# Two-layer graph and attention kernel: one-hots, router pooling, softmax sums and low parts in another order

## The chip, the cores and the metric

One core of a Trainium2 chip runs the kernel. The metric is the device time of the whole kernel in microseconds, as the median of several runs. Five engines work side by side, each through its own list of instructions: TensorE (PE, with PEld for the loading of its weights), VectorE (DVE), ScalarE (ACT), GpSimd (POOL) and SyncE (SP), which here only issues transfers. They wait for each other on semaphores.

## The reference

256 tokens of 512 features pass through two layers with a graph of 4096 edges. Cut to what matters:

```python
xn = layernorm(x)
x = x + gnn0(xn)            # dinv*(A + I)*dinv @ (xn @ W) + b, A from the edges, 0 or 1
      + linear_attention(xn)  # q, k = elu(.)+1; out = q (k^T v) / (q sum k), then @ Wp
xn = layernorm(x)
sel = argmax(relu(mean(xn) @ r_w1 + r_b1) @ r_w2 + r_b2)
x = x + gqa(xn, expert sel of 3)        # softmax attention, 8 heads of 64
xn = layernorm(x)
x = x + gated_messages(xn, edge_weight) # softmax of the edge weights by source, two segment sums, MLP
      + performer(xn)                   # exp features, linear attention
pooled = mean(x)                        # x itself, not normalised here
h = gelu(pooled @ router_w1.T + router_b1)
idx_s, idx_t = argmax of either half of (h @ router_w2.T + router_b2)
spatial  = attention(ln(x), expert idx_s of 4, q scaled by 64**-0.5)   # "sp"
temporal = xt + causal_attention(xt = ln(x), expert idx_t of 4)        # "tm"
x = x + cross_attention(spatial, temporal)                             # "cr"
x = x + gelu(ln(x) @ mlp_w1.T + mlp_b1) @ mlp_w2.T + mlp_b2            # 512 -> 2048 -> 512
```

The input of the last layer is itself a layer norm of the sum (the kernel calls it X3), so the kernel's second router pools normalised sums.

## The kernel before

Tokens are two tiles of 128 (`NT` = 2, index `t`), features four chunks of 128 (`DC` = 4, index `c`). Every product of fp32 values is made of three matmuls: each operand is split into a high part, rounded to the type that TensorE multiplies, and a low part, the difference. Weights come in quarters of 128x512 (256 KB): SP loads a quarter into a ring of slots (`wraw`), ACT rounds it to `wh` (line 1757, `weight_high`), and POOL subtracts to get `wl` (line 2047, `weight_low`), save for those quarters that `LOW_ON_VECTOR` (line 190) gives to DVE (line 1228). Of mix_k that is quarter 3, of ffn_k and sp_k all four. A semaphore counts highs and lows; PE waits for each quarter, multiplies the highs as soon as they are there (lines 624, 645) and adds the two products with lows behind (lines 565 to 578). Activations get high parts by ACT and low parts by DVE in the same way.

Each engine has one block, and the order in it is written out by hand. PE's order is at lines 926 to 1155, DVE's at 1428 to 1745; the blocks of ACT, POOL and SP begin at 1746, 2017 and 446. PSUM banks rotate by a list of jobs: `take` waits until the bank's former job was read, `filled` waits for PE, `stored` for the reading of it.

First stretch, to the adjacency product. PE turns the first norm (`xT0`), makes mix_v for both tiles (`both_tiles`, 616), mix_k, mix_q and gnn, with groups of edge counts between them. Those are products of one-hots that DVE writes: `target_hots`, `source_hots` with edge weights, and `plain_hots` (1211) for groups 6, 7 and 5, which only count edges. DVE also writes the sums of linear attention for each pair of heads side by side into the diagonal blocks of `KV` (`diagonals`, 1265), which the head products (793) wait for. After the last counts (`late_counts`) PE turns the count table (967), DVE adds the identity (1509), sums the degrees, POOL takes the power -1/2 of it, DVE scales, and the adjacency product starts (984). POOL adds two bias rows to X for two tiles each, four additions of 128x512 (2094 to 2099), and makes the lows of mix_p after them.

First route. PE turns the norm (`xT1`), sums over the tokens, and runs the router; DVE writes the index `ridx` (1324); SP waits for it, reads it and loads the fourth quarters of the chosen ffn expert and all that follows.

Each softmax attention (`attention`, 1338) works on eight heads. DVE inverts the sums of four heads at a time (1345) and copies each inverse over the 64 columns of its head (1346); PE waits for this `big` (900) before it turns the probability sums into the output's scale.

Second route. After per_o, the performer's projection, DVE takes statistics of the sums in PSUM (`ln_stats`, 1182), POOL the power -1/2 of the variance plus epsilon (2037), DVE writes the normalised tile XN (1187), ACT copies the same, and PE sums XN over the tokens against a column of ones (1112), one column per chunk. `pool_c`, the hidden layer, Gelu (1958, with the load of its table in front) and the logits follow, then `ridx` for sp and tm. `keep_warm(n)` is n matmuls that nobody uses.

`sp` scales its queries by 1/8 (`SCALE`) and writes them to Q, from which ACT takes the high and DVE the low part; the scores (852) need `QR` and `KR`, the keys with their low parts (1410). `spatial_low` (1326) writes the low parts of the spatial output for cr_q, in the two banks of `sp_o`.

## Time and profile before

| | before |
|---|---|
| median of 3 runs | 341.87 us (341.69 to 342.08) |
| profiled execution | 341.91 us, of which the span is 340.1 |
| granted TensorE clock over the span | 0.994 |
| PE busy | 321.3 us (94%), PEld 275.1 |
| DVE, ACT, POOL busy | 231.3, 195.5, 196.6 us |
| read from memory | 44.99 MB, 134 GB/s on average |

The span is the time from the first to the last recorded instruction. Busy is the time in which an engine had an instruction under way; waits are not in it. A row of the timeline gives start and duration in us, engine, line of the code, operation, result <- operands with their sizes, the count of instructions merged into the row, and in brackets how long the engine had been idle before and what it then waited for.

### The profile page before, as it was taken

The page shows a single profiled execution, that of the slowest core. Times are in us where ns is not written, and L with a number is a line of the kernel's source. Part 1 is how long each engine was busy: PE and PEld are TensorE (multiplying, and loading weights), DVE is VectorE, ACT ScalarE, POOL GpSimd, SP SyncE. Part 2 cuts the span into 40 slices and gives each one's busy share as a digit, 9 for nine tenths or more (in the row PEclk, how much of TensorE's full clock was granted, in tenths as well). Part 3 has the DMA queues.
Part 4 walks back from the last instruction along what each step waited for, and adds up shares of the span by engine and source line. Part 5 has one row for each costly group of instructions (what it writes and reads, how often), then busy time and mean ns, then how long its engine had stood idle before and what let it go on. Part 6 is the DMA issues. An engine that isn't in the chain of part 4 may idle for free. (4 is left out here: it accounts for less than half of the span.)

```text
span 340.1 us, 6449 instructions
## 1 busy us (share of the span) xinstructions
PE 321.3 (94%) x2223; PEld 275.1 (81%) x2223; DVE 231.3 (68%) x422; ACT 195.5 (57%) x464; POOL 196.6 (58%) x172
## 2 busy tenths in 40 slices
PE   7999989999989999999989799999999989999996
PEld 7789767699766899977888579878799857899884
DVE  4999997649696613586587786165528888999700
ACT  3898959446993433342467893466726783475300
POOL 4888740145991582600246997384676981679900
PEclk9999999999999999999989999999999999999999
DMA  7970570039994071000038998043133551000000
GB/s 230 350 295 1 129 251 1 2 116 291 387 336 142 29 182 44 27 2 0 0 113 264 364 392 305 25 144 135 71 135 113 196 170 64 31 3 1 2 31 31
DMA packets 25842, 45.93 MB, mean 135 GB/s; under 512 B 3794, under 2 KB 3794, under 8 KB 25810
## 3 DMA queue, kind: packets, MB, share of 16 engines
q1 hardware_dynamic: 25522, 45.47, 40.2%
q8 instruction: 18, 0.29, 0.4%
q14 instruction: 14, 0.11, 0.1%
q10 hardware_dynamic: 288, 0.05, 0.1%
HBM read 44.99 MB, written 0.52 MB: 134 GB/s over the span
## 5 line engine op out<-in xcount | busy, mean ns | idle before, releaser
L2047 POOL TENSOR_TENSOR wl<-wraw,wh 128x512 fp32r<-128x512 f32 x123 | 166.3, 1352 | 59.5 <-ACT wh L1757 48.3
L1757 ACT CAST wh<-wraw 128x512 fp32r<-128x512 f32 (+1 forms) x136 | 77.6, 623 | 20.6 <-PE bank L569 6.9
L578 PE MATMUL bank<-XT,wh 128*128 128x256 f32 x208 | 51.5, 286 | 1.4 <-issue 0.6
L578 PE MATMUL bank<-XT,wl 128*128 128x256 f32 x208 | 50.9, 283 | 0.0
L578 PEld LDWEIGHTS bank<-XT,wh 128*128 128x128 f32 x208 | 39.8, 191 | 2.8 <-issue 1.4
L578 PEld LDWEIGHTS bank<-XT,wl 128*128 128x128 f32 x208 | 39.8, 191 | 0.0
L2037 POOL TENSOR_TENSOR rstd<-ve,half 128x1 f32<-128x1 f32 x14 | 8.2, 589 | 46.9 <-DVE ve L1182 43.0
L1816 ACT ACTIVATE PR<-bank,nmax 128x256 f32<-128x256 f32 (+1 forms) x64 | 28.9, 468 | 6.0 <-DVE nmax L1356 3.1
L585 PE MATMUL bank<-XT,wh 128*128 128x256 f32 x208 | 28.7, 283 | 0.0
L585 PEld LDWEIGHTS bank<-XT,wh 128*128 128x128 f32 x208 | 26.6, 192 | 0.0
L565 PE MATMUL bank<-wh,XT 128*128 128x512 f32 x56 | 22.8, 408 | 1.5 <-POOL wl L2047 1.5
L1370 DVE COPY PT<-bank 128x512 f32<-128x512 f32 (+1 forms) x32 | 19.7, 646 | 5.0 <-PE bank L873 5.0
L565 PE MATMUL bank<-wl,XT 128*128 128x512 f32 x56 | 22.0, 393 | 0.0
L550 PE MATMUL bank<-ident 128*128 128x128 f32 x114 | 17.7, 313 | 1.7 <-POOL half L2067 1.7
L1228 DVE TENSOR_TENSOR wl<-wraw,wh 128x512 fp32r<-128x512 f32 x13 | 15.1, 1200 | 5.9 <-ACT wh L1757 5.9
L550 PEld LDWEIGHTS bank<-ident 128*128 128x128 f32 x114 | 16.6, 227 | 1.9 <-POOL half L2067 1.7
L1359 DVE TENSOR_REDUCE nmax<-bank 128x2 f32<-128x512 f32 x24 | 15.1, 682 | 3.1 <-PE bank L852 3.1
L887 PE MATMUL bank<-PT,V 128*64 128x256 f32 (+1 forms) x128 | 16.5, 378 | 0.1
L873 PE MATMUL bank<-ident,PR 128*128 128x128 f32 x120 | 16.3, 276 | 0.0
L569 PE MATMUL bank<-wh,XT 128*128 128x512 f32 x56 | 15.2, 392 | 0.0
L873 PEld LDWEIGHTS bank<-ident,PR 128*128 128x128 f32 x120 | 13.3, 141 | 1.6 <-ACT PR L1816 0.2
L565 PEld LDWEIGHTS bank<-wh,XT 128*128 128x128 f32 x56 | 10.5, 188 | 5.0 <-POOL wl L2047 2.8
(314 smaller groups left out, 717.4 us busy)
## 6 DMA issues: line engine op xcount, KB each, us to landing
wraw<-in_weights SPq DMA_DIRECT2D x88, 256.0 KB, 5.9
wraw<-in_sp_w SPq DMA_DIRECT2D x28, 256.0 KB, 4.6
wraw<-in_ffn_w SPq DMA_DIRECT2D x24, 256.0 KB, 6.6
wraw<-in_tm_w SPq DMA_DIRECT2D x16, 256.0 KB, 7.1
rslot<-in_rows SPq DMA_DIRECT2D x9, 256.0 KB, 6.4
X<-in_x SPq DMA_DIRECT2D x2, 256.0 KB, 3.2
router_w<-in_routers SPq DMA_DIRECT2D x1, 512.0 KB
out<-ZN SPq DMA_DIRECT2D x2, 256.0 KB, 2.0
```

The costliest lines, as they stand in the source:

```text
L550: mm(ps[:, 0:P], ident[:, :], ident[:, :], start=True, stop=True)
L565: mm(ps[:, :], src[0][:, c, token(t)], part, start=begin and c == i == 0, stop=False)
L569: last = mm(ps[:, :], src[1][:, c, token(t)], parts(quarter(w, c))[0], start=False, stop=c == DC - 1)
L578: mm(ps[:, f * N:(f + 1) * N], part[:, token(2 * (j % 2) + f)], src[0][:, c, :], start=begin, stop=False, skip_group_check=True)
L585: last = mm(ps[:, f * N:(f + 1) * N], parts(quarter(w, c))[0][:, token(2 * (j % 2) + f)], src[1][:, c, :], start=False, stop=c == DC - 1, ...
L873: last = transpose(ps[:, token(i)], PR[:, h % 4, q * N + k * P:q * N + (k + 1) * P], ident[:, :])
L887: last = mm(acc[p // 2][s, at + skip:at + N], V[:, t, p, s], PT[:, h % 4, t * N:(t + 1) * N - skip], start=at == t == 0, stop=at > 0 and t ...
L1228: v.tensor_tensor(lo, raw(k), hi.bitcast(F32), ALU.subtract).then_inc(low_done[1], 1)
L1370: v.tensor_copy(PT[:, h % 4, 0:w], bank(f"{name}.t{h}")[:, 0:w]).then_inc(read_of(f"{name}.t{h}"), 1)
L1757: s.copy(parts(k)[0], raw(k, choice)).then_inc(high_done, 1)
L1816: last = s.activation(PR[:, h % 4, t * N:t * N + keys], bank(f"{name}.s{h}")[:, t * N:t * N + keys], ACT.Exp, bias=nmax[:, h, t:t + 1], ac ...
L2047: g.tensor_tensor(lo, raw(k, choice), hi.bitcast(F32), ALU.subtract).then_inc(low_done[0], 1)
```

## The change

In ten places, each engine's order or one operation of it is altered:

1. DVE makes the lows of mix_k (now two quarters, 2 and 3) ahead of `target_hots(1)`; `diagonals` no longer stand behind `plain_hots(6)`; groups 6 and 7 come next, then the heads' outputs, then group 5. PE counts 6 and 7 ahead of `heads_to_features` and 5 behind. POOL makes the lows of mix_p first and adds the bias rows after the last plain one-hots.
2. `both_tiles` begins with two quarters for tile 0, before tile 1 is there.
3. The four pieces of `edge_sums(7)` are cut up and put between the steps of turn and router.
4. DVE makes the lows of the fourth quarters of ffn_q and sp_q too.
5. The spread of the inverted sums is a `tensor_reduce` with maximum over an axis of one element, and no longer a copy.
6. The second router pools the raw sums X (copied by ACT from PSUM right after the variance) against the column of factors `rstd`, and adds the product of -mean and factor, broadcast, by one more matmul per tile. An unused Gelu ahead of it loads the table. The eight warm matmuls in front are gone, the two between the tiles are four, and two more follow. XN is made from X in SBUF.
7. The queries of sp are not scaled; the scale sits in the weights and biases of sp_k. ACT and DVE take the parts of the query from PSUM, without Q in between.
8. SP reads the index of tm in front of the row of sp_v, and not in front of sp_k.
9. `spatial_low` runs in two halves, one ahead of tm's last head pair and one behind its probabilities.
10. The first matmuls of up need the first chunk only.

```diff
@@ -187,7 +187,8 @@
-LOW_ON_VECTOR = [4 * WEIGHTS.index(w) + c for w, cs in (("mix_v", (1, 3)), ("mix_k", (3,)), ("mix_q", (1, 3)), ("ffn_k", range(DC)),
+LOW_ON_VECTOR = [4 * WEIGHTS.index(w) + c for w, cs in (("mix_v", (1, 3)), ("mix_k", (2, 3)), ("mix_q", (1, 3)), ("ffn_q", (3,)), ("ffn_k", range(DC)),
+                                                        ("sp_q", (3,)),
                                                         ("sp_k", range(DC))) for c in cs]
@@ -502,8 +504,6 @@
                     index["sp"] = nc.sync.value_load(ridx[0:1, 2:3], min_val=0, max_val=K1 - 1)
-                if w == "sp_k":
-                    index["tm"] = nc.sync.value_load(ridx[0:1, 3:4], min_val=0, max_val=K1 - 1)
                 for name in ROW_BEFORE.get(w, []):
...
@@ -511,6 +511,7 @@
                 if w == "sp_v":
+                    index["tm"] = nc.sync.value_load(ridx[0:1, 3:4], min_val=0, max_val=K1 - 1)
                     load_row("sp_v")
@@ -617,13 +618,16 @@
                 pss = [take(f"{w}.{t}") for t in range(NT)]
-                for c in range(DC + LAG):
+                for t in range(NT):
+                    high_out(pe, f"xT0.{t}")
+                    for c in range(LAG):
+                        pe.wait_ge(high_done, quarter(w, c) + 1)
+                        mm(pss[t][:, :], src[0][:, c, token(t)], parts(quarter(w, c))[0], start=c == 0, stop=False)
+                for c in range(LAG, DC + LAG):
                     if c < DC:
...
                         for t in range(NT):
-                            mm(pss[t][:, :], src[0][:, c, token(t)], parts(quarter(w, c))[0], start=c == 0, stop=False)
-                    if c < LAG:
-                        continue
+                            mm(pss[t][:, :], src[0][:, c, token(t)], parts(quarter(w, c))[0], start=False, stop=False)
                     if c == LAG:
@@ -743,10 +755,9 @@
-            def late_counts():
-                ps = take("cnt.late")
-                for g in PLAIN_ORDER:
+            def late_counts(ps, gs):
...
+                    last.then_inc(full_of("cnt.late"), 1)
+            def edge_sums(g, cs, ts=range(NT)):
...
                 for c in cs:
-                    for t in range(NT):
+                    for t in ts:
                         src, end = h[:, c, 0, token(t)], g == SCALED_ORDER[-1] and c == EG - 1
@@ -957,8 +967,10 @@
             edge_group(4)
-            late_counts()
+            counts = take("cnt.late")
+            late_counts(counts, PLAIN_ORDER[:-1])
             heads_to_features("mix")
+            late_counts(counts, PLAIN_ORDER[-1:])
@@ -986,11 +998,16 @@
             edge_sums(6, range(EG))
-            to_features("xT1", XN, LN_FFN)
-            edge_sums(7, range(1))
+            turn_tile("xT1", XN, LN_FFN, 0)
+            edge_sums(7, range(1), range(1))
+            turn_tile("xT1", XN, LN_FFN, 1)
+            edge_sums(7, range(1), range(1, NT))
+            edge_sums(7, range(1, 2))
             router_hidden(0)
+            edge_sums(7, range(2, 3), range(1))
             router_logits(0)
-            edge_sums(7, range(1, EG))
+            edge_sums(7, range(2, 3), range(1, NT))
+            edge_sums(7, range(3, EG))
             edge_sums(5, range(EG))
@@ -1104,21 +1121,28 @@
-            keep_warm(8)
             sums = take("r1.sum")
-            for t in range(NT):
-                pe.wait_ge(ln_out, 2 * LN_X3 + t + 1)
+            def pool_tokens(t):
+                stored(pe, f"per_o.{t}")
+                pe.wait_ge(mean_scaled, t + 1)
                 for c in range(DC):
-                    last = mm(sums[:, c:c + 1], XN[:, t, token(c)], V[:, 0, 0, P:P + 1], start=t == c == 0,
-                              stop=t == NT - 1, skip_group_check=True)
-                if t == 0:
-                    keep_warm(2)
-            last.then_inc(full_of("r1.sum"), 1)
+                    mm(sums[:, c:c + 1], X[:, t, token(c)], rstd[:, t:t + 1], start=t == c == 0, stop=False,
+                       skip_group_check=True)
+                return mm(sums[:, 0:DC], V[:, 0, 0, P:P + 1].broadcast_to([P, P]),
+                          pool_t[:, t, 0:1].broadcast_to([P, DC]), start=False, stop=t == NT - 1, skip_group_check=True)
+            pool_tokens(0)
+            keep_warm(4)
+            pool_tokens(1).then_inc(full_of("r1.sum"), 1)
+            keep_warm(2)
+            router_hidden(1)
+            pe.wait_ge(ln_out, 2 * LN_X3 + NT)
             turned = [take(f"xT3.{j}") for j in range(2)]
             turn_chunks("xT3", turned, ZN, LN_Z, 0)
-            router_hidden(1)
+            router_logits(1)
             turn_chunks("xT3", turned, ZN, LN_Z, 1)
-            router_logits(1)
             keep_warm(8)
@@ -1343,8 +1370,9 @@
                     link(v.reciprocal(rprob[:, :, hs].rearrange("p t h -> p h t"), psum_[:, hs, :]))
-                    v.tensor_copy(spread(j).rearrange("p t (h n) -> p t h n", n=64),
-                                  rprob[:, :, hs].unsqueeze(3).broadcast_to([P, NT, 4, 64])).then_inc(sums_inverted, 1)
+                    v.tensor_reduce(spread(j).rearrange("p t (h n) -> p t h n", n=64),
+                                    rprob[:, :, hs].unsqueeze(3).broadcast_to([P, NT, 4, 64]).unsqueeze(4), AX.X, ALU.max)\
+                        .then_inc(sums_inverted, 1)
@@ -1448,8 +1476,8 @@
             target_hots(0)
+            weight_low("mix_k")
             target_hots(1)
-            weight_low("mix_k")
             source_hots(1)
...
@@ -1480,14 +1508,14 @@
                 elu_out(2 + j, qphi_m[:, 2 * j:2 * j + 2, :].rearrange("p c n -> p (c n)"))
-            plain_hots(6)
             source_hots(4)
...
             diagonals("mix")
-            for g in PLAIN_ORDER[1:]:
+            for g in PLAIN_ORDER[:-1]:
                 plain_hots(g)
...
                 linear_out("mix", t)
+            plain_hots(PLAIN_ORDER[-1])
@@ -1538,6 +1566,8 @@
                 turned_low("xT1", XT, t)
+            dve.wait_ge(route_ready, 1)
+            weight_low("ffn_q", v.value_load(ridx[0:1, 0:1], min_val=0, max_val=K0 - 1))
             weight_low("ffn_k")
...
-            for t in range(NT):
-                ln_apply(LN_X3, t, bank(f"per_o.{t}")[:, :].unsqueeze(1).broadcast_to([P, NT, D]), XN)
-                normed_variance(t)
+            filled(dve, "per_o.0")
+            ln_stats(LN_X3, 0, sums_of(0))
+            pooled_mean(0)
+            stored(dve, "per_o.0")
+            ln_apply(LN_X3, 0, X, XN)
+            filled(dve, "per_o.1")
+            ln_stats(LN_X3, 1, sums_of(1))
+            normed_variance(0)
+            pooled_mean(1)
+            stored(dve, "per_o.1")
+            ln_apply(LN_X3, 1, X, XN)
+            normed_variance(1)
             for t in range(NT):
                 dve.wait_ge(ln_rstd, 2 * LN_Z + t + 1)
-                v.tensor_scalar(ZN[:, t, :], XN[:, t, :], rstd[:, t:t + 1], None, ALU.mult).then_inc(ln_out, 1)
+                v.tensor_scalar(ZN[:, t, :], XN[:, t, :], rstd[:, NT + t:NT + t + 1], None, ALU.mult).then_inc(ln_out, 1)
             route(1, K1, 2, lambda: scale_shift("xT3.1", xsf, 1, "ns_w", "ns_b").then_inc(full_form, 1))
@@ -1668,14 +1712,22 @@
+            dve.wait_ge(route_ready, 2)
+            weight_low("sp_q", v.value_load(ridx[0:1, 2:3], min_val=0, max_val=K1 - 1))
             weight_low("sp_k")
...
             dve.wait_ge(scol_loaded, 16)
-            for j in range(2):
-                scaled_query(f"sp_q.{j}", j, lambda c: scol[:, c:c + 1])
-            for j in range(2):
-                query_low("sp", j)
+            v.tensor_scalar(scol[:, DC:2 * DC], scol[:, DC:2 * DC], SCALE, None, ALU.mult).then_inc(key_bias, 1)
+            dve.wait_ge(key_bias, 1)
+            for j in range(2):
+                job = f"sp_q.{j}"
+                dve.wait_ge(q_high, 2 * SPLIT_SCORES.index("sp") + j + 1)
+                for f in range(2):
+                    c = 2 * j + f
+                    last = v.scalar_tensor_tensor(QR[1][:, c, :], bank(job)[:, f * N:(f + 1) * N], scol[:, c:c + 1],
+                                                  QR[0][:, c, :].bitcast(F32), ALU.add, ALU.subtract)
+                last.then_inc(read_of(job), 1)
             for j in range(2):
@@ -1687,7 +1739,7 @@
             value_row(0, "tm_v")
-            attention("tm", lambda: value_row(1, "tm_v"), behind_probs=spatial_low)
+            attention("tm", lambda: value_row(1, "tm_v"), lambda: spatial_low(0), lambda: spatial_low(1))
             for j in range(2):
@@ -1754,7 +1806,8 @@
                     filled(act, LAST_JOB[WEIGHTS[i - SPLIT]])
-                s.copy(parts(k)[0], raw(k, choice)).then_inc(high_done, 1)
+                scale = SCALE if WEIGHTS[i] == "sp_k" else 1.0
+                s.activation(parts(k)[0], raw(k, choice), ACT.Copy, scale=scale).then_inc(high_done, 1)
@@ -1852,9 +1907,13 @@
-            def query_high(name):
+            def query_high(name, bias=None):
                 for j in range(2):
+                    if bias:
+                        filled(act, f"{name}_q.{j}")
+                        shifted(f"{name}_q.{j}", QR[0], bias, j).then_inc(q_high, 1)
+                        continue
                     stored(act, f"{name}_q.{j}")
@@ -1949,8 +2008,10 @@
             turned_high("per.oT", OT)
-            for t in range(NT):
-                act.wait_ge(ln_out, 2 * LN_X3 + t + 1)
+            act.wait_ge(params_loaded, 16 * 7)
+            s.activation(hid_c[:, :], column("r1_b1"), ACT.Gelu)
@@ -1973,9 +2034,10 @@
             weight_high("sp_v")
-            query_high("sp")
+            act.wait_ge(scol_loaded, 16)
+            query_high("sp", lambda c: scol[:, c:c + 1])
             weight_high("tm_q")
-            act.wait_ge(scol_loaded, 16)
+            act.wait_ge(key_bias, 1)
             key_high("sp", lambda c: scol[:, DC + c:DC + c + 1])
@@ -2091,6 +2155,8 @@
             assert made[0] == ALL_CONSTS
+            weight_low("mix_p")
+            pool.wait_ge(hots_plain, len(PLAIN_ORDER))
             for i, name in enumerate(("gnn", "mix_p")):
...
@@ -2098,8 +2164,6 @@
-            pool.wait_ge(hots_plain, 1)
-            weight_low("mix_p")
             pool.wait_ge(deg_ready, 1)
```

## Rows read from the trace of the kernel before

**Rows 1.** Page, part 1: busy time, share of the span, instructions.
```profile
PE 321.3 (94%) x2223; PEld 275.1 (81%) x2223; DVE 231.3 (68%) x422; ACT 195.5 (57%) x464; POOL 196.6 (58%) x172
```
**Rows 2.** Waits of PE: line, waited for, us in total, times, longest.
```profile
PE bank L900 <- DVE big L1346: 2.0, 4, 0.9
```
**Rows 3.** Timeline from the start to the adjacency product.
```profile
9.76 1.63 PE L624 MATMUL bank<-wh,XT 128*128 128x512 f32 x6
...
16.95 0.50 PE L565 MATMUL bank<-wh,XT 128*128 128x512 f32 x1 [0.58 <-POOL wl L2047]
...
38.35 2.56 DVE L1217 TENSOR_SCALAR PR<-iota,edge_f 128x256 bf16<-128x256 bf16 x8
...
43.91 1.36 PE L793 MATMUL bank<-KV,Q 128*128 128x130 f32 x10 [1.71 <-DVE KV L1274]
...
43.88 3.50 DVE L1217 TENSOR_SCALAR PT<-iota,edge_f 128x256 bf16<-128x256 bf16 x7
...
47.30 1.64 DVE L1217 TENSOR_SCALAR hot<-iota,edge_f 128x256 bf16<-128x256 bf16 x8
...
53.70 0.60 PE L967 MATMUL bank<-ident,XN 128*128 128x128 f32 x4
...
55.13 0.49 DVE L1509 TENSOR_TENSOR XN<-XN,ident 128x128 f32<-128x128 f32 x2
...
57.92 0.70 PE L984 MATMUL bank<-ZN,XN 128*128 128x512 f32 x1
```
**Rows 4.** Timeline of the first route and of ffn_k.
```profile
70.38 0.14 DVE L1324 TENSOR_SCALAR ridx<-r 1x1 int32<-1x1 f32 x1
...
80.89 0.39 PE L578 MATMUL bank<-XT,wh 128*128 128x256 f32 x1 [0.37 <-DVE wl L1228]
```
**Rows 5.** Timeline around the first attention: a reduction, POOL's lows, the spreads.
```profile
81.53 0.69 DVE L1547 TENSOR_REDUCE rowsum<-att 128x2 f32<-128x512 f32 x1
...
98.05 5.39 POOL L2047 TENSOR_TENSOR wl<-wraw,wh 128x512 fp32r<-128x512 f32 x4
...
99.31 0.20 DVE L1345 RECIPROCAL rprob<-psum_ 128x8 f32<-128x8 f32 x1
...
99.54 1.41 DVE L1346 COPY big<-rprob 128x512 f32<-128x512 f32 x1
...
102.97 0.75 DVE L1346 COPY big<-rprob 128x512 f32<-128x512 f32 x1
```
**Rows 6.** Timeline of the second route, up to the first scores of sp.
```profile
166.49 0.95 PE L1112 MATMUL bank<-V,XN 128*128 128x1 f32 x8
...
167.66 1.28 ACT L1958 ACT_TABLE_LOAD   x1
...
168.96 0.26 ACT L1958 ACTIVATE hid_c<-bank,col 128x1 f32<-128x1 f32 x1
...
187.78 2.59 ACT L1757 CAST wh<-wraw 128x512 fp32r<-128x512 f32 x4 [1.47 <-DMA wraw<-in_tm_w]
...
192.07 1.10 PE L852 MATMUL bank<-KR,QR 64*128 64x256 f32 x14 [1.67 <-DVE KR L1410]
```
**Rows 7.** Windows: length, busy PE, PEld, DVE, ACT, POOL, clock, DMA share, GB/s.
```profile
163.00:173.00 10.00, 9.68 (x71) 8.94 (x69) 7.10 (x24) 6.35 (x12) 1.73 (x3) 0.83 0.00 0
```
**Rows 8.** Timeline at the ends of tm's and cr's attention.
```profile
240.82 0.43 DVE L1346 COPY big<-rprob 128x512 f32<-128x512 f32 x1
...
241.63 1.65 DVE L1333 SCALAR_TENSOR_TENSOR XT<-bank,scol,XT 128x256 fp32r<-128x256 f32 x4
...
243.38 0.36 PE L578 MATMUL bank<-XT,wh 128*128 128x256 f32 x1 [0.62 <-issue]
...
274.39 1.01 DVE L1346 COPY big<-rprob 128x512 f32<-128x512 f32 x1
...
277.43 0.92 DVE L1346 COPY big<-rprob 128x512 f32<-128x512 f32 x1
```
**Rows 9.** Timeline at the start of up.
```profile
291.24 0.36 PE L578 MATMUL bank<-XT,wh 128*128 128x256 f32 x1 [0.42 <-ACT XT L1837]
```

73 lines of the change are left out of this document (46 added, 27 removed).

## The prediction, made before the changed kernel ran

> **What bounds the kernel now.** I read the page's busy line first: TensorE (PE) is at matmuls for 321.3 of 340.1 us [rows 1], so only its waits, some 19 us, can be won without taking matmuls away, and this change takes hardly any away. Second, the list of what PE waited for, longest in total first: the spread copies (`big`), four times, 2.0 us [rows 2]. The other waits are single ones, so I went on to the timeline of all engines in each stretch that an edit touches, and asked there: what released PE, what chain had led to that, and what would be late next. Everywhere else PE is back to back, and a shift simply passes through. The profiled execution took 341.91 us with a span of 340.1; the median of the runs is 341.87. I sum against 341.91; the 0.04 between them is nothing here.
>
> **A fact used throughout.** A VectorE (DVE) operation whose operands all lie in SBUF waits for the GpSimd (POOL) tensor_tensor in progress. The one-hots show it: eight small tensor_scalar take 1.64 us when POOL is idle, and seven take 3.50 when POOL computes low parts [rows 3]. DVE operations that read a PSUM bank keep their time.
>
> **Start to the adjacency product (gain 1.5).**
> (a) PE's first matmul on `XT` starts at 9.76, when ACT has just cast the second tile [rows 3]; half of the first two quarters now needs the first tile only: 0 to 0.2, I take 0.2.
> (b) At 16.95 PE was idle 0.58 for POOL's third `mix_k` low [rows 3]. With that one on DVE, ahead of `target_hots(1)`, POOL's queue is one shorter; with the refill of the pipeline I count 0.8. DVE gets 0.9 more work, and has it back before the exponentials of `mix_k` (it waited for ACT there). With (a), PE arrives at the end of edge group 3 1.0 us earlier.
> (c) The diagonals stood behind `plain_hots(6)` (2.56) and source hots; PE was idle 1.71 at 43.91 for them [rows 3]. Without the 2.56 they are done near 41.1, and PE, free near 41.0, starts at 41.3: 2.6 earlier than 43.91. The low parts of `mix_p` now run before POOL's bias additions, which wait for the last one-hots, so groups 6 and 7 cost 1.64 each and are ready before PE has finished edge group 4. Heads go ahead of the last count group; PE then waits for group 5 about as long as it waited for the second tile's heads before. PE starts `mix_p` 2.6 to 2.7 earlier.
> (d) Here some is given back. From the turn of the count table (53.70) to the first adjacency matmul (57.92) a chain of DVE and POOL takes 4.2 us, and PE only just fills it with `mix_p` [rows 3]. The turn moves to 51.0. The chain's DVE part is behind by 0.3 (casts and counts still run), and two of its operations, the identity additions (0.49 for both), have two SBUF operands. POOL's four bias additions now start near 48.2, when the last one-hots are there, and four such operations take 5.39 [rows 5]: they end near 53.65, where the identity additions would have started at 52.8. So 0.9 more is lost: the product starts near 56.4, 1.5 earlier, with 2.4 if they don't collide and 0.4 if POOL ends 1 us later.
>
> **First route (gain 0).** The pieces of edge sums fill PE's waits at the turn, the router and its logits, so that PE reaches `ffn_q` up to 0.7 earlier within the stretch (the small waits that I add up there; ridx at 70.38, and the load and first cast behind it, allow no more). But PE then meets the low of the fourth `ffn_k` quarter at 80.89, where it already waited 0.37; the load of it was issued only after ridx, and that chain (10.5 us from ridx at 70.38) doesn't get shorter [rows 4]. What PE gains before, it waits here. It can't gain where the last link stays, so 0. The fourth `ffn_q` low on DVE frees POOL by one operation, but PE is not waiting for that last. Bounds: 0 to 1.1, if the transfer of that quarter is quicker.
>
> **Sums spread by a maximum (gain 0.75 + 0.6 − 0.2).** The copy took 1.41 in the first attention while POOL was busy without a pause, and 1.01 and 0.92 in the last; beside an idle POOL it took 0.43 [rows 5, 8]. A tensor_reduce of 128x512 from SBUF took 0.69 [rows 5], but with two outputs, not 512; a reciprocal (one SBUF input) ran in 0.20 inside POOL's block [rows 5]. I take 0.69, not held. Bounds: 0.43 and, if held like the copy, 1.41. First attention: 1.41 − 0.69 = 0.72, and of the second's 0.75 − 0.69 half, as PE's work on the values hides a part: 0.75. Last: (1.01 − 0.69) + (0.92 − 0.69) = 0.55, with 0.05 of the casts behind: 0.6. In `sp` and `tm` the second copy ran uncontended, and PE started right behind it: each loses 0.26 (`tm`'s is in the sum below), so −0.2 for `sp`.
> The Trainium skill (VectorE: DVE Perf Modes, The perf-mode tier table) says that tensor_reduce has only the 1x mode where an fp32 tensor_copy in SBUF has 2x, and the Trainium skill (GPSIMD Engine Reference, Key points) that contention is with 2-port modes and two SBUF inputs. The 0.69 against 0.43 and the reciprocal agree; a reduce that starts under a running POOL operation is in no row here.
>
> **Second route (gain 1.8).** Before, the chain is: statistics, POOL's factor, the second tile normalised by DVE, the pooling matmuls (from 166.49, 0.95), `pool_c`, hidden layer, `hid_c` at 168.96 [rows 6]. Now the pooling matmuls take the raw sums and the factor: one pass of DVE over a tile leaves the chain (0.8, estimated from the 0.69 of the reduction over as many elements [rows 5] and the two links around it), and a one-column operation takes its place (about 0.25, as `hid_c`'s 0.26). The first tile's pooling and the wait behind it leave the chain too, the second's grows by one matmul: together another 0.7 to 0.8. I take 1.35 for `hid_c`, and as much for ridx. The table load that a dummy Gelu takes forward (1.28, from 167.66) ended 0.02 before `hid_c` started [rows 6], while the hidden layer had ended shortly before: worth 0.1 to 0.2, included. The next load (Exp) stays where it is.
> The Trainium skill (ScalarE: Activation LUTs, What ACT_TABLE_LOAD costs) adds a drain, some 2.66 us a switch: by that the sum would have 1.2 more. Rows 6 show `hid_c` 0.02 behind the load, so I leave it out.
> Then SP: one index load leaves the front of the stream of transfers (0.55, an estimate from how far apart transfers are issued with and without such a load; no row shows it alone), so `sp_k` is issued 1.35 + 0.55 = 1.9 earlier. Of PE's waits here the last, 1.67 at 192.07, decides: the first scores need `KR` lows, these the key highs, these the four `tm_q` casts in front, and these wait for a transfer (ACT idle 1.47 before 187.78) [rows 6]. The transfer queue is the limit, so it all moves by about 1.9; I take 1.8. All that PE wins before 192.07 (fourth `sp_q` low by DVE, no scaled `Q` copies) is hidden by this. Bounds: 1.0 (the moved index load holds `tm_q`: 1.35, less the DVE's index load) and 2.4.
> A cover that goes: eight warm matmuls. In 163 to 173 the granted clock was already 0.83 on average [rows 7], that is a stretch at 1.2 GHz, and it fell in warm matmuls where it cost nothing. With less on PE there it may fall later; up to 1.7 on dense matmuls, of which the wait at the scores hides 1 to 2. I take 0.
>
> **`tm` into `cr_q` (gain 0.35).** PE was idle 0.62 at 243.38 (listed as issue): `cr_q` takes the banks of `sp_o`, and the last of DVE's four reads of them ends as it starts (241.63 + 1.65 = 243.28) [rows 8]. Two of these move into a DVE pause. 0.8 less in front of the bank's release, 0.26 more for the spread: PE is then bound by its own values, 0.35.
>
> **MLP (gain 0.45).** `up` starts at 291.24, idle 0.42 for the second of two activations; the first is now enough [rows 9]. 0.3 to 0.5, since PE then has work for the second's time.
>
> **Sum.** 1.5 + 0 + 0.75 − 0.2 + 0.6 + 1.8 + 0.35 + 0.45 = 5.25; 341.91 − 5.25 = 336.66, so 336.7 us.
>
> **Rivals.**
> A. The first stretch gives nearly all back: POOL's additions end a microsecond later or are stretched by DVE, and with the second route at its low end: 1.1 + 0.8 less, 338.6. For: the chain was just covered before. Against: the additions start early. 18%.
> B. The maximum is held by POOL like the copy: 1.35 less, and 0.2 of `sp` stays: 338.1. Against: reciprocal. 10%.
> C. The first route's transfer is quicker and its 0.7 to 1.1 stays, or the additions miss the identity step: 335.6. For: between issue and cast nothing but the transfer. 17%.
> D. Slower. The maximum pays for each of its 512 windows of one element. Six of the eight spreads are on PE's path, with copies of 1.41, 0.75, 1.01, 0.92 and twice 0.43, mean 0.83; the other gains are 5.25 − 1.15, and 0.26 that `tm` gets back, 4.36. So from 0.83 + 4.36/6 = 1.55 us an operation the kernel gets slower; at 2.2 it is 341.91 + 6 × 1.37 − 4.36 = 345.8. No row has more than a few outputs. 4%.
> E. The change doesn't do what it says: the clock falls in dense matmuls behind the second route and again later, or waits only move: 340.0 to 341.9. 4%.
> The forecast, 335.9 to 337.7, has 47%. The range 334.9 to 339.2 leaves out D, most of E and the ends of A and C. What a measurement can tell from no change is about 0.2%. Faster 0.93, same 0.03, slower 0.04.
>
> **What would show it.** L1346's successor at 0.65 to 0.75 in every attention, also inside POOL's block (B, D otherwise). No PE wait for `KV` over 0.5; a new wait at the adjacency product behind `deg` (A: over 1.5 us, C: none), and POOL's additions at 48 to 54. `ffn_q` early but the wait at `ffn_k` grown from 0.37 to about 1.1. ridx of the second route some 1.3 closer to the last `per_o` matmul, and still a wait of over 1 us before the first `sp` scores. Wrong would make it above all a transfer stream with other latencies and a spread far from 0.69.

## The result and the profile after

| | before | after |
|---|---|---|
| median of 20 runs each | 341.70 us | 337.41 us (336.37 to 341.63) |
| ratio after / before | | 0.988 (95% interval 0.986 to 0.990) |
| profiled execution | 341.91 us, span 340.1 | 337.46 us, span 335.7 |

The changed kernel is 1.2% faster: 4.3 us by the medians, 4.4 by the two profiled spans, where 5.2 was forecast. The busy line of the changed kernel, which answers to [rows 1]:

```profile
PE 320.8 (96%) x2219; PEld 273.9 (82%) x2219; DVE 225.1 (67%) x426; ACT 196.7 (59%) x467; POOL 192.2 (57%) x169
```

PE has four matmuls less and 0.5 us less work, so 3.9 of the 4.4 are waits that are gone. What PE still waits for, from the same view as [rows 2] (line, waited for, us in total, times, longest):

```profile
PE bank L649 <- ACT wh L1810: 2.3, 2, 2.1
...
PE bank L864 <- DVE KR L1438: 1.5, 1, 1.5
PE bank L579 <- DVE wl L1256: 1.1, 1, 1.1
...
PE bank L996 <- DVE XN L1542: 0.9, 1, 0.9
PE bank L912 <- DVE big L1373: 0.7, 3, 0.4
```

The waits for `big` fell from 2.0 to 0.7, those for `KV` and the third mix_k low are gone in this profile. New are the wait at the adjacency product (L996) and 0.7 more at ffn_k (L579), both as the prediction said; the key lows (L864) are still waited for. The longest wait now, 2.1 us (L649), is for the first cast of sp_q behind the second route; it was 1.0 before. It is no loss of its own: sp_q starts 1.77 to 1.79 us behind ridx in both kernels, and PE, done earlier, waits longer for it.

To see where the time came from I cut the span at seven instructions (called marks below) that both kernels have. The timeline of the changed kernel:

```profile
57.03 3.27 PE L996 MATMUL bank<-ZN,XN 128*128 128x512 f32 x7 [0.85 <-DVE XN L1542]
...
87.48 1.69 PE L864 MATMUL bank<-KR,QR 64*128 64x256 f32 x24
...
139.18 0.38 PE L1076 MATMUL bank<-ident,big 128*128 128x128 f32 x2
...
169.42 0.16 DVE L1352 TENSOR_SCALAR ridx<-r 1x2 int32<-1x2 f32 x1
...
188.76 1.46 PE L864 MATMUL bank<-KR,QR 64*128 64x256 f32 x20 [1.52 <-DVE KR L1438]
...
260.09 1.69 PE L864 MATMUL bank<-KR,QR 64*128 64x256 f32 x24
...
284.61 0.63 PE L729 MATMUL bank<-ident,ZN 128*128 128x128 f32 x4 [0.68 <-DVE ZN L1211]
```

And those of the kernel before that stand in no group (57.92 and 192.07 are in [rows 3] and [rows 6]):

```profile
88.70 1.58 PE L852 MATMUL bank<-KR,QR 64*128 64x256 f32 x21
...
140.92 0.38 PE L1059 MATMUL bank<-ident,big 128*128 128x128 f32 x2
...
172.14 0.16 DVE L1324 TENSOR_SCALAR ridx<-r 1x2 int32<-1x2 f32 x1
...
263.56 1.70 PE L852 MATMUL bank<-KR,QR 64*128 64x256 f32 x24
...
288.60 0.63 PE L717 MATMUL bank<-ident,ZN 128*128 128x128 f32 x4 [0.68 <-DVE ZN L1187]
```

The differences of these starts, taken section by section, with a second profile of the changed kernel (the first experiment) beside them:

| section | forecast | after | second profile |
|---|---|---|---|
| start to adjacency product | -1.5 | -0.89 | -1.38 |
| to the first ffn scores (first route) | 0 | -0.33 | -0.67 |
| ffn attention, to the performer | -0.75 | -0.52 | -0.81 |
| to ridx of the second route | -1.35 | -0.98 | -0.77 |
| ridx to the first sp scores | -0.45 | -0.59 | -0.77 |
| sp and tm, to the cr scores | -0.15 | -0.16 | -0.16 |
| cr attention, to its end | -0.6 | -0.52 | -0.51 |
| MLP | -0.45 | -0.42 | -0.43 |
| sum | -5.25 | -4.41 | -5.50 |

The last three sections agree to 0.01 between the two profiles. The five before them differ by 0.2 to 0.5 each with nothing changed. A verdict on one section's 0.3 us needs more than one profile, and the experiments are read in that way: by the distance between two such marks, not by the span.

### The profile page after: what moved, and what is told of

It is laid out like the page before. It is cut to its first block and busy times, and to the rows that moved or that the text cites. A ratio compares the mean times of both kernels' runs of the same rounds, so it can differ in the third digit from the quotient of the medians.

```text
span 335.7 us, 6455 instructions
## 1 busy us (share of the span) xinstructions
PE 320.8 (96%) x2219; PEld 273.9 (82%) x2219; DVE 225.1 (67%) x426; ACT 196.7 (59%) x467; POOL 192.2 (57%) x169
## 5 line engine op out<-in xcount | busy, mean ns | idle before, releaser
L2111 POOL TENSOR_TENSOR wl<-wraw,wh 128x512 fp32r<-128x512 f32 x120 | 162.1, 1351 | 60.8 <-ACT wh L1810 51.5
L1810 ACT ACTIVATE wh<-wraw 128x512 fp32r<-128x512 f32 (+1 forms) x136 | 78.4, 629 | 18.2 <-PE bank L570 6.9
L579 PE MATMUL bank<-XT,wh 128*128 128x256 f32 x208 | 51.8, 287 | 1.1 <-DVE wl L1256 1.1
L579 PE MATMUL bank<-XT,wl 128*128 128x256 f32 x208 | 51.0, 283 | 0.0
L579 PEld LDWEIGHTS bank<-XT,wh 128*128 128x128 f32 x208 | 39.8, 191 | 2.7 <-DVE wl L1256 1.3
L579 PEld LDWEIGHTS bank<-XT,wl 128*128 128x128 f32 x208 | 39.8, 191 | 0.0
L551 PE MATMUL bank<-ident 128*128 128x128 f32 x106 | 16.3, 310 | 1.7 <-POOL half L2131 1.7
L551 PEld LDWEIGHTS bank<-ident 128*128 128x128 f32 x106 | 15.2, 223 | 1.8 <-POOL half L2131 1.7
L1256 DVE TENSOR_TENSOR wl<-wraw,wh 128x512 fp32r<-128x512 f32 x12 | 12.4, 1069 | 3.7 <-ACT wh L1810 3.7
```

Source lines behind the costliest of these rows:

```text
L551: mm(ps[:, 0:P], ident[:, :], ident[:, :], start=True, stop=True)
L579: mm(ps[:, f * N:(f + 1) * N], part[:, token(2 * (j % 2) + f)], src[0][:, c, :], start=begin, stop=False, skip_group_check=True)
L1810: s.activation(parts(k)[0], raw(k, choice), ACT.Copy, scale=scale).then_inc(high_done, 1)
L2111: g.tensor_tensor(lo, raw(k, choice), hi.bitcast(F32), ALU.subtract).then_inc(low_done[0], 1)
```

## The experiments

Times "from ridx to the scores" below are from the start of the second route's ridx to the first sp scores: 19.93 before, 19.34 after.

The experiments ran on three chips, and there the kernel before took 342.3 to 342.7 us, for 341.70 in the result. So a median of theirs is not to be held against 337.41; the ratio to the kernel before on the same chip is, and the changed kernel's is 0.988 (0.986 to 0.990). Of the intervals below only those of part 1 alone and of the two kernels with the three added edits lie clear of that. The others, 0.988 for the copies, 0.989 for the old pooling, 0.987 without biases, 0.985 for the early addition, 0.982 for the key highs and 0.990 without the Gelu, each with an interval of 0.004 to 0.007 to either side, do not tell the edit from no edit; for these the marks are all the evidence there is, with one profile each. The kernels for tm's index (337.57) and for the low parts (338.01) were executed only once.

**The same kernel again.** No edit.

> The changed kernel itself, profiled once more. Two things differed between profiles of this stretch without any edit that could explain it: where the granted clock falls to half in the second route (not at all in the changed kernel's profile, for 3.4 or 6.8 us in seven of the others), and single transfers that SyncE took 0.9 to 1.4 us to issue. Theory: the clock falls during or right behind the router's small matmuls at a different place in each execution, and what it costs depends on what it hits: from nothing (warm matmuls) to 1.5 us (the chain to ridx). Then this profile shows a fall somewhere in 163 to 176, and from the second tile's output to ridx it is 0 to 1.5 us longer than in the first profile. Rival: the changed kernel holds the clock: 1.00 throughout again, and the same lengths to 0.2.

Median 338.24 (336.38 to 341.75), ratio 0.991 (0.987 to 0.994), span 334.6. The window from 163 to 170, columns as in [rows 7], of the first profile of the changed kernel, and then of the second:

```profile
163.00:170.00 7.00, 5.92 (x52) 5.36 (x50) 4.64 (x19) 3.99 (x10) 1.43 (x3) 1.00 0.00 0
```
```profile
163.00:170.00 7.00, 6.59 (x44) 6.19 (x43) 4.63 (x17) 4.37 (x10) 0.65 (x1) 0.76 0.00 0
```

The granted clock was 1.00 in one and 0.76 in the other: half speed (1.2 GHz) for 3.4 us from 165.8 on, in the midst of the router's small matmuls. From the performer's mark to ridx it is 30.45 for 30.24, so this fall cost 0.2. The theory holds: the fall belongs to no edit. It shows in the run times too: of this kernel's 27 executions the 8 with a clock of 0.990 or less over the span took 338.9 to 341.8 us, the 19 others 336.4 to 338.4.

**Copies again.**

```diff
-                    v.tensor_reduce(spread(j)..., rprob....unsqueeze(4), AX.X, ALU.max)
+                    v.tensor_copy(spread(j)..., rprob...)
```

> The changed kernel with the spread of the inverted sums as a copy again (part 5 undone). Theory: a copy between two SBUF tiles waits for the GpSimd tensor_tensor under way, the maximum does not. Then the copies of the first and the last attention take 0.75 to 1.4 us again, those of sp and tm 0.43, PE's wait for `big` grows from 0.7 to about 2.0 us in total, and the span from 335.7 to 336.6 (+0.9 = 0.75 + 0.6 - 0.2 - 0.26). Rival: the copies were long only because of where they fell in GpSimd's queue, and now fall elsewhere: at most +0.3.

Median 338.39, span 336.4. The first attention, the maximum (changed kernel) and then the copy:

```profile
94.15 8.07 POOL L2111 TENSOR_TENSOR wl<-wraw,wh 128x512 fp32r<-128x512 f32 x6
98.37 0.20 DVE L1372 RECIPROCAL rprob<-psum_ 128x8 f32<-128x8 f32 x1
98.60 0.69 DVE L1373 TENSOR_REDUCE big<-rprob 128x512 f32<-128x512 f32 x1
```
```profile
97.87 4.05 POOL L2110 TENSOR_TENSOR wl<-wraw,wh 128x512 fp32r<-128x512 f32 x3
98.04 0.20 DVE L1372 RECIPROCAL rprob<-psum_ 128x8 f32<-128x8 f32 x1
98.27 1.16 DVE L1373 COPY big<-rprob 128x512 f32<-128x512 f32 x1
...
101.45 0.76 DVE L1373 COPY big<-rprob 128x512 f32<-128x512 f32 x1
```

The maximum starts inside a block of POOL's low parts and takes 0.69, as it does in all eight places; the copy takes 1.16 and 0.76 there, 1.03 and 0.90 in the last attention. Marks against the changed kernel: first attention +0.56 (+0.85 against its second profile), last +0.53, sp and tm together -0.49. So the maximum is worth 0.6 to 0.9 net here, with the 0.9 expected at the upper end; a copy's price depends on where in POOL's operation it falls (1.41 before, 1.16 now). In sp and tm the first copy was held too (1.39 and 1.19 us), and PE did not wait for it; what counts there is the second, 0.43 for 0.69.

**No bias additions.** The biases of the graph and of mix_p are left out of X.

```diff
...
-                    g.tensor_tensor(X[:, t, :], X[:, t, :], row(name), ALU.add).then_inc(biases_added, 1)
...
```

> The changed kernel without the four additions of two bias rows to X on GpSimd (the graph and mix_p biases are left out). Theory of the prediction: these additions hold VectorE's two identity additions (1.24 us for both, against 0.49 in the kernel before), so the adjacency product starts 0.75 earlier, at 56.3, PE's wait in front of it falls from 0.85 to 0.1, and the span from 335.7 to 335.0. Rival: the chain is late because VectorE writes two low parts of 0.65 each between the count table and the identity additions: the wait stays above 0.6 and the span within 0.2.

Changed kernel, then this one:

```profile
48.99 5.40 POOL L2164 TENSOR_TENSOR X<-X,rslot 128x512 f32<-128x512 f32 x4 [9.29 <-issue]
...
53.49 1.24 DVE L1537 TENSOR_TENSOR XN<-XN,ident 128x128 f32<-128x128 f32 x2
```
```profile
53.40 0.49 DVE L1537 TENSOR_TENSOR XN<-XN,ident 128x128 f32<-128x128 f32 x2
...
56.19 1.98 PE L996 MATMUL bank<-ZN,XN 128*128 128x512 f32 x4
```

The identity additions take 0.49 again, and the product starts without a wait, 0.84 earlier. That is the collision of step (d), shown. The span fell by 1.8, a microsecond more than this explains; what lies beyond is in front of the ffn scores and between ridx and the sp scores (18.63 for 19.34), where profiles differ anyway.

**One addition early.** The first of the four behind group 7, three behind group 5.

```diff
-            pool.wait_ge(hots_plain, len(PLAIN_ORDER))
+            pool.wait_ge(hots_plain, len(PLAIN_ORDER) - 1)
...
+                    if i == t == 0:
+                        pool.wait_ge(hots_plain, len(PLAIN_ORDER))
```

> The changed kernel with the first of GpSimd's four bias additions behind plain group 7, the other three behind group 5 as before. Without any of them the wait in front of the adjacency product was gone (0.85 us). Theory (they hold the two identity additions): the last addition ends 1.35 earlier, near 53.0 and ahead of the identity additions, which take 0.5 again; the product starts 0.75 earlier, the wait is under 0.2, span 335.0. Rival: the early addition holds the one-hots of group 5 by as much: the wait at the counts grows from 0.42 to 1.1 and nothing is won.

```profile
45.09 1.28 POOL L2164 TENSOR_TENSOR X<-X,rslot 128x512 f32<-128x512 f32 x1 [5.41 <-issue]
...
48.89 1.05 PE L765 MATMUL bank<-hot 128*128 128x256 bf16 x8 [0.43 <-DVE hot L1241]
49.34 4.04 POOL L2164 TENSOR_TENSOR X<-X,rslot 128x512 f32<-128x512 f32 x3 [2.97 <-DVE hot L1241]
...
53.47 0.50 DVE L1537 TENSOR_TENSOR XN<-XN,ident 128x128 f32<-128x128 f32 x2
...
56.27 1.98 PE L996 MATMUL bank<-ZN,XN 128*128 128x512 f32 x4
```

All 0.75 us are won, and the wait for group 5 stays at 0.43. One distance shows this without the scatter of the loads: from the first head product to the adjacency product it is 15.03 to 15.06 us in the nine profiles with four late additions, and 14.31 or 14.32 in the four without them or with one early. The span did not show it (336.2, median 337.95), because this profile met the clock's fall at its worst place, for 6.8 us from 163.4. The window from 163 to 170 and the hidden layer of the router, whose eight matmuls took 0.95 in the changed kernel:

```profile
163.00:170.00 7.00, 7.00 (x37) 6.63 (x38) 2.78 (x11) 3.62 (x9) 0.65 (x1) 0.53 0.00 0
```
```profile
164.41 1.71 PE L831 MATMUL bank<-pool_c,router_w 128*128 128x1 f32 x8
```

From the performer's mark to ridx it took 32.41 for 30.24: 2.2 us for one fall of the clock on a chain.

**Part 1 alone.** The kernel before with item 1 of the change and the third mix_k low on DVE.

> The kernel before with part 1 alone (order of one-hots, diagonals, low parts and GpSimd's additions in the first stretch, third mix_k low by VectorE). Theory: this is all that moves the adjacency product: it starts at 56.5 to 57.2 for 57.92, PE's waits for `KV` (1.71) and for the third mix_k low are gone, a wait of 0.8 in front of the product is new; what follows keeps its length, and the span is 339.1 to 339.4 for 340.1. Rival: what is won is lost again at ffn_k, whose last quarter lands no earlier: span 339.9 or more.

Median 340.23, ratio 0.994 (0.991 to 0.997), span 338.8: 1.3 less.

```profile
52.77 1.23 DVE L1511 TENSOR_TENSOR XN<-XN,ident 128x128 f32<-128x128 f32 x2
...
56.30 1.99 PE L986 MATMUL bank<-ZN,XN 128*128 128x512 f32 x4 [0.84 <-DVE XN L1516]
```

The product starts 1.62 earlier, with the collision in it (1.23); the head products start at 41.25, 2.66 earlier. The rival loses: only 0.29 of it is gone again at the first ffn scores, and a part of that may be the clock, which fell in this profile alone in the first route too (3.4 us from 67.0).

**Pooling as before.** Part 6 undone, all else as changed.

```diff
-                    mm(sums[:, c:c + 1], X[:, t, token(c)], rstd[:, t:t + 1], ...)
+                    last = mm(sums[:, c:c + 1], XN[:, t, token(c)], V[:, 0, 0, P:P + 1], ...)
...
-            s.activation(hid_c[:, :], column("r1_b1"), ACT.Gelu)
...
```

> The changed kernel with the second router's pooling as before (part 6 undone: normalised tile pooled, warm matmuls and the place of the table load as before). Theory: from the last per_o matmul's end to hid_c it is 4.8 us in the changed kernel and 5.9 in the kernel before; with the old pooling 5.9 again, ridx 1.0 later, the last transfers of tm_q 1.0 later, the first sp scores 1.0 later, span 336.7. Rival: the order of casts and the transfers already under way set the scores, the route's index does not: span +0.3 at most.

Median 338.50, span 335.3, which looks as if the new pooling brought nothing. The marks say otherwise. From the performer's mark to ridx it took 31.86 us for 30.24, of which a fall of the clock over the hidden layer is a part (1.54 for its eight matmuls, 0.6 more). So some 1.0 is the pooling's, as expected. Part_1's profile says the same without a fall on that way: with the second route of the kernel before it took 31.22, 0.98 more. But from ridx to the scores it took only 18.05, 1.3 less than in the changed kernel. SP's queue tells why, changed kernel and then this one (start, us, the issues merged into the row):

```profile
174.23 1.85 SPq L484 DMA_DIRECT2D wraw<-in_sp_w  x2
```
```profile
175.12 0.90 SPq L484 DMA_DIRECT2D wraw<-in_sp_w  x2
```

Two issues took 1.85 us in the one and 0.90 in the other: a single one of the pair took 1.29 instead of 0.34. Over the profiles of kernels with the casts in this order, the distance from ridx to the scores follows that one issue: 18.05 with none slow, 18.63 to 19.16 with one of 0.9, 19.31 to 19.93 with one of 1.3 to 1.4.

**tm's index in front of sp_k.**

```diff
+                if w == "sp_k":
+                    index["tm"] = nc.sync.value_load(ridx[0:1, 3:4], min_val=0, max_val=K1 - 1)
...
                 if w == "sp_v":
-                    index["tm"] = nc.sync.value_load(ridx[0:1, 3:4], min_val=0, max_val=K1 - 1)
```

> The changed kernel with SyncE reading tm's index in front of sp_k again (part 8 undone). Theory of the prediction: the load of the index, 0.55 us, delays every transfer behind the route. From ridx to the issue of sp_k's first free quarter 0.55 more (1.0 in the changed kernel), and from ridx to the first scores 0.55 more, unless one of the single slow issues (1.0 to 1.4 us for 0.34), of which the changed kernel's profile has one here and the kernel without biases none, changes that by 1.0. Rival: the transfers catch up behind it, as the same load then is missing in front of sp_v: scores at most 0.2 later.

The first four issues behind the route, changed kernel and then this one:

```profile
170.41 2.73 SPq L484 DMA_DIRECT2D wraw<-in_sp_w  x4
```
```profile
171.47 2.50 SPq L484 DMA_DIRECT2D wraw<-in_sp_w  x4
```

They begin 0.99 behind ridx there and 1.52 here, as expected, but from ridx to the scores it takes 18.91, with a slow issue of 0.93: in the middle of its class (18.63 to 19.16). No loss shows. Four such issues in a row need 2.1 us; in 2.73 SP also waited for a free slot ahead of the fourth, and a part of that wait the index load covers (2.50). With the next issue, of sp's columns, the 0.5 is caught up, 4.23 behind ridx in the one and 4.22 in the other:

```profile
173.65 0.33 SPq L511 DMA_DIRECT2D scol<-in_sp_cols  x1
```
```profile
174.16 0.33 SPq L513 DMA_DIRECT2D scol<-in_sp_cols  x1
```

There is more to see in these rows. The scores wait for the quarters of tm_q, and in front of those the index load stands in either order. Less what the slow issue took too long, the first of them is issued 8.1 us behind ridx with the load in front of sp_k (this kernel and the one before) and 8.7 with the load in front of sp_v (changed kernel): the edit made that transfer 0.6 later, and in the start of the scores no trace of it shows.

**Key highs ahead of the casts.**

```diff
-            weight_high("tm_q")
             act.wait_ge(key_bias, 1)
             key_high("sp", lambda c: scol[:, DC + c:DC + c + 1])
+            weight_high("tm_q")
```

> The changed kernel with one order altered on ScalarE: the high parts of sp's keys ahead of the four tm_q casts. Theory of the prediction: PE's wait of 1.5 us in front of the sp scores is for key lows, these for key highs, and these stand behind casts that wait for transfers. Then the wait goes, the scores start at 187.3 to 187.5 for 188.76, and the span is 334.4 to 334.9 (a part is given back where the first exponentials stand behind eight casts). Rival: VectorE's queue (the query's low parts until 184.4) or the transfers hold the scores anyway: span within 0.3 of 335.7.

Median 336.44, span 334.9, ridx to the scores 17.70 for 19.34:

```profile
184.78 0.84 ACT L1892 ACTIVATE KR<-bank,scol 128x256 fp32r<-128x256 f32 x2 [0.67 <-PE bank L586]
185.51 4.53 ACT L1810 ACTIVATE wh<-wraw 128x512 fp32r<-128x512 f32 x8
...
187.42 1.70 PE L864 MATMUL bank<-KR,QR 64*128 64x256 f32 x24
...
193.44 0.83 PE L864 MATMUL bank<-KR,QR 64*128 64x256 f32 x9 [0.51 <-ACT PR L1869]
```

PE starts the scores without a wait, and ACT now waits for PE. 0.56 is given back by the cr scores, for the most part at 193.44, where the probabilities stand behind eight casts: 1.1 us net. The slow issue was there in both (1.30 and 1.29), and key_first had a fall of the clock in sp_q besides (3.4 us from 172.6) that the changed kernel had not, so the 1.64 is rather too little. So it was ACT's order that tied the scores to tm_q's transfers. The other profiles say how tightly: in all eleven with the casts first, the scores start 2.32 or 2.33 us behind the start of the fourth tm_q cast, be that early or late.

**The three together, and with more warm matmuls.** `best` adds to key_first the early addition and the copy in sp and tm; `best_warm` has `keep_warm(16)` for 8 in front of sp_q.

```diff
+                    if name in ("sp", "tm"):
+                        v.tensor_copy(...).then_inc(sums_inverted, 1)
+                        return
...
-            keep_warm(8)
+            keep_warm(16)
             routed_halves("sp_q", ...)
```

> The changed kernel with three more edits: sp's key highs ahead of the tm_q casts on ScalarE, one bias addition early on GpSimd, and the spread as a copy in sp and tm, where GpSimd is idle or the copy took 0.43, but as a maximum in the first and the last attention. By the theories behind each, from the changed kernel's 335.7: 1.1 + 0.75 + 0.45 less, span 333.4, and a median some 2.3 below the changed kernel's. Rival: the gains overlap or a copy is held again: 334.5 or more.

> The three added edits, and 16 warm matmuls for 8 in front of sp_q, where PE was idle for 2.1 us and the clock fell right behind it in two of these kernels' profiles (171.6 to 175 at half the clock). Theory: with PE busy there, the clock does not fall at sp_q, the dense matmuls there keep their pace, and the scores start 0 to 1 us earlier: span 333.1 to 334.1, and fewer executions over 337. Rival: the fall comes from the small matmuls before and only moves: no difference.

best: median 335.89, ratio 0.979 (0.974 to 0.984), span 334.1, 0.7 more than expected. The product starts at 56.48 without a wait and the scores 17.69 behind ridx; but 1.2 more than in the changed kernel lies between there and the cr scores, though the copies save 0.5: two waits of PE for probabilities, 0.29 and 0.86, as ACT's tm_q and tm_k casts, which stand in front of them, now each wait for their transfer. best_warm: median 336.57, ratio 0.982 (0.979 to 0.985), beside 0.991 (0.987 to 0.994) for the changed kernel on the same chip. The intervals do not touch, so these three edits are a gain; the warm matmuls are not shown to be one. In its profile the clock fell at 164.99 for 6.8 us and not at sp_q. Since the place differs between executions of one kernel, one profile does not say whether the warm matmuls moved it; of six executions two took over 337 us, for one of six of best, so the fewer slow ones that were expected are not there either. The span was 336.4 for the 333.1 to 334.1 expected: 2.2 us went to the fall before ridx, and PE waited 2.0 for the last ffn_k low, for 1.1 in the changed kernel. From ridx to the scores it took 17.00 for best's 17.69. PE has next to no wait there in either, and from the start of sp_q to the scores it needed 14.87 us in best_warm and 15.91 in best, whose clock fell for 3.4 us from 171.3: so a fall costs some 1.0 us there once the scores wait for nothing else.

**Without the early Gelu.**

```diff
-            s.activation(hid_c[:, :], column("r1_b1"), ACT.Gelu)
```

> The changed kernel without the unused Gelu that loads the table ahead. By the rows of before: the load (1.28) then starts behind pool_c and ends 0.15 later than the hidden layer, so from pool_c to hid_c it is 1.45 to 1.50 us for 1.34, and the span within 0.2 of the changed kernel's. The Trainium skill (ScalarE: Activation LUTs, What ACT_TABLE_LOAD costs) adds a drain, 2.66 us in all: by that it would be 2.8 us from pool_c to hid_c, and 1.5 more of span.

```profile
164.22 0.16 ACT L2015 COPY pool_c<-bank 128x4 f32<-128x4 f32 x1 [1.69 <-PE bank L1133]
164.41 1.28 ACT L2017 ACT_TABLE_LOAD   x1
...
165.70 0.26 ACT L2017 ACTIVATE hid_c<-bank,col 128x1 f32<-128x1 f32 x1
```

From pool_c to hid_c 1.48 us, 1.34 with it: so 0.14 is what the early load wins. Median 337.77, span 335.2. The drain that the Trainium skill states (ScalarE: Activation LUTs, What ACT_TABLE_LOAD costs) does not show: `hid_c` starts 0.01 behind the load.

**Low parts back to GpSimd.**

```diff
-("ffn_q", (3,)), ... ("sp_q", (3,)),
```

> The changed kernel with the fourth low parts of ffn_q and sp_q on GpSimd again (part 4 undone). Theory of the prediction: nothing, since PE waits behind each for something later (the last ffn_k quarter; the key lows of sp). From ridx to the first scores of ffn and of sp the times stay within 0.3, PE has a wait for GpSimd's low part of up to 0.8 in sp_q, as before, and the wait for the key lows is shorter by it. Rival: GpSimd, one operation later in each, hands on its delay to the scores: 0.5 to 1.3 us later.

From the adjacency product to the ffn scores 30.14 (30.45 and 30.11 in the changed kernel's two profiles): nothing. In sp_q PE waits 0.94 for POOL and at the key lows 1.91 for 1.52, so it was not traded; ridx to the scores is 19.73 with a slow issue of 1.29, 0.39 above the changed kernel with the same. The 0.39 is not the low part's. The fourth tm_q cast waited for its transfer:

```profile
186.96 0.63 ACT L1805 ACTIVATE wh<-wraw 128x512 fp32r<-128x512 f32 x1 [0.67 <-DMA wraw<-in_tm_w]
```

It starts 17.41 us behind ridx, for 17.01 in the changed kernel, where it followed the third with a gap of 0.05, and the scores stand 2.32 us behind it here too. So part 4 is worth nothing at either place, as forecast.

## Why the prediction was right, and where not

**Right, and shown by a run of its own.** The mechanisms of the first stretch: the diagonals (2.6 forecast, 2.66 in part_1), group 5's wait (0.5 forecast, 0.42), and the collision that gives 0.75 back (0.72 by the distance from the head products). In part_1 the adjacency product came 1.62 earlier, for 1.5. The maximum at 0.69 everywhere, beside a busy GpSimd as beside an idle one; the Trainium skill (VectorE: DVE Perf Modes, The perf-mode tier table) gives tensor_reduce the 1x mode only, and the trace agrees in that it took more than the uncontended copy's 0.43. The last three sections, to 0.08 each. That ffn_k would take what was won in front of it: the wait of 0.37 [rows 4] grew to 1.10 in the first profile, and from ridx to its end it took 10.47 us for 10.51; in the second, PE waited 0.64 for a low part of ffn_v instead.

**Mis-sized.** The first stretch, 1.5. Eight profiles (the changed kernel's two and six experiments that leave this stretch alone) have the product 0.23 to 1.38 us earlier than the 57.92 of the kernel before, 0.85 on average, and none reaches part_1's 1.62. What spreads them is the landing of the first weights, for which the forecast had no term: ACT waited 0.2 to 1.8 us for a quarter that it cast between 11.4 and 12.7 us (10.8 in part_1), the later that cast, as a rule the later the head products, at 41.50 to 42.66 for part_1's 41.25, and in eight of the twelve profiles PE again waited 0.25 to 0.69 for `KV`. For example, without the Gelu, an edit far behind:

```profile
42.19 2.03 PE L805 MATMUL bank<-KV,Q 128*128 128x130 f32 x16 [0.67 <-DVE KV L1302]
```

The kernel before has one profile here, and no run takes part 2 alone, so how much of the 0.85 is chance, and whether part 2 has a share in the lateness, stays open. In the changed kernel's first profile everything was late from the start (ACT cast the first tile at 8.85, for 8.28 before). Term (a) is seen at its own place, where PE's first matmul on `XT` starts 0.2 us before ACT has finished the second tile, and no longer behind it; at the product nothing of it is left.

The first route: 0 forecast, 0.33 and 0.67 found. Its part up to ridx is 12.46 us in both kernels. Behind it, PE's waits for a low part of ffn_v differ from profile to profile (0.25 before, none and 0.64 after), which I had left out, and the rest goes with the transfer. The second route: 1.35 forecast for `hid_c` and for ridx. From the variance of the second tile to `pool_c` it took 2.47 us for 3.42, and from there to `hid_c` 1.34 for 1.48: 1.1 in all, of which 0.98 are left at ridx. The early table load is within its 0.1 to 0.2; it is the pooling, 0.95 for some 1.2, that was priced too high. The ffn attention: 0.52 in the first profile, 0.81 in the second, for 0.75.

So the sum came out near (4.4 in one profile, 5.5 in the other, for 5.25) in part because errors cancel: less than forecast in the first stretch and to ridx, and some in the first route, where none was forecast. That is luck.

Parts 2, 3, 7, 9 and 10 had no run of their own; for them only the sums of their sections stand.

**Wrong step.** "One index load leaves the front of the stream", 0.55. tm_index shows nothing of it, as far as one profile can. The load stood beside a wait for a ring slot, and where the edit put it, it still stands in front of tm_q. That this section still came out near the forecast is no merit of the step: with the slow issue it moves by more than the step was worth, and part_1, whose second route is that of the kernel before, has 19.54 for its 19.93. The conclusion drawn from it, that the transfers alone set the scores, was half of the truth: they did so through the order of ACT's casts, which key_first undid.

"A fact used throughout" is wider than what the runs bear out: copies, tensor_scalars and tensor_tensors with all operands in SBUF were held by GpSimd's operation, the reciprocal (0.20) and the maximum (0.69) were not. The forecast used it for the first kind only and left the price of the maximum open between 0.43 and 1.41.

**Rivals.** A's collision came, but no larger than in the forecast. B and D fall by the 0.69 (B's sum gives 338.0, not 338.1). Of C, a part is there: 0.3 to 0.7 of the first route stayed. E named the fall of the clock and priced it as rare and 0 in the forecast: it is in 10 of the 12 experiments' profiles in this stretch. Where it begins in front of ridx it costs 0.2 to 2.2 us. Where it begins behind, the wait for the transfers hides it (no_gelu's 19.38 beside 19.34), and only the kernels with the key highs first pay for it, 1.0 in best. It was in the profile before too [rows 7], where it began behind `hid_c`. This, and not a term of the sum, is most of what spreads the runs over 5 us.

## What to carry to other kernels

Before costing a stall, ask what stands in the queue of the engine that releases it: the key highs waited for transfers that had nothing to do with them, and one moved line was worth more than several of the ten edits. A copy, tensor_scalar or tensor_tensor of VectorE whose operands all lie in SBUF is priced by what GpSimd does at that moment; taking another form of the same operation (a maximum over one element) or starting GpSimd's work 1.3 us earlier both avoid it. Where run-to-run spread is larger than the edit, compare distances between marks in the traces of several kernels, and name a single slow transfer or a fall of the clock before believing a term.

## What the runs showed of the hardware

A tensor_reduce of 128x512 with 512 outputs takes as long as with two (0.69), and ran beside GpSimd's tensor_tensor in the same time, where an equal copy took 0.43 alone and up to 1.50 beside it. The issue of one of SP's equal transfers takes 0.34 us as a rule and 0.9 to 1.4 now and then, at the same few places; in front of a chain of loads that goes with 0.6 to 1.9 us more from ridx to the scores. The granted clock fell to half for 3.4 or 6.8 us in the second route in most profiles of it, behind or within matmuls of one column, at a place that differs between executions of one kernel.
